# Moving the loads and stores of x from SyncE's queue to ScalarE's, and a wait of VectorE behind the odd band's remainder

### What does this kernel compute?

```python
v = group_norm(x, 32 groups)                     # no affine part
f = relu(einsum('nchw,oc->nohw', v, W_conv) + b_conv)     # 512 -> 128 channels
g = relu(v.mean((2, 3)) @ W_conv.T + b_conv)     # one number per image and channel
kern1 = ((g * wk + bk) * wck + bck)              # 5x5 taps per image and channel
kern2 = ((g * wk2 + bk2) * wck2 + bck2)          # 3x3 taps, dilation 2
o1, o2 = depthwise(f, kern1), depthwise(f, kern2)
y = concat([W_fuse @ o1 + b_fuse, W_fuse @ o2 + b_fuse], channels)   # 128 -> 256 each
return x + y
```

### What was edited?

SyncE's loop keeps the turns. ScalarE's step issues a load behind its rounding of the even band and a store behind that of the odd band. In VectorE's step the wait for a load stands behind the odd band's remainder. On ScalarE the first image and the last but one are taken out of the loop.

```diff
@@ -218,6 +218,7 @@
         t_done = sem("t_done")
         windows_read = sem("windows_read")
         sp_paced = sem("sp_paced")
+        dve_paced = sem("dve_paced")
         odd_done = sem("odd_done")
         even_done = sem("even_done")
         oh_ready = sem("oh_ready")
@@ -247,6 +248,8 @@
 
         def y_no(g, h):
             return 2 * g + h + 1
+
+        START = 16 * (AHEAD - GROUPS)
 
         def loaded(n, j):
             return 16 * (group_no(n, j) - GROUPS + 1)
@@ -282,7 +285,6 @@
 
                 sp.wait_ge(x_loaded, loaded(1, k - GROUPS))
 
-            START = 16 * (AHEAD - GROUPS)
             sp.sem_inc(y_stored, START)
 
             def transpose(g, j, first=False):
@@ -296,47 +298,13 @@
                 sp.dma_start_transpose(ft[:, sl, :, :].rearrange("p a (q c) -> p (a q) c", c=CM),
                                        fp[:, :, :].rearrange("p a m -> p (a m)")).then_inc(t_done, 16)
 
-            def store(k, loads=True, earlier=True):
-
-                sp.wait_ge(y_added, Y_START + y_no(k + 1, 1))
-                sp.sem_inc(sp_paced, 1)
-                if earlier:
-
-                    sp.wait_ge(y_stored, 16 * k + START)
-                    sp.sem_inc(sp_paced, 1)
-                    sp.wait_ge(x_loaded, 16 * k + START if loads else START + 16 * (CHUNKS - AHEAD))
-                    sp.sem_inc(sp_paced, 1)
-                sp.dma_start(out_chunks[k // GROUPS, :, :, bass.ds(k % GROUPS * CHUNK, CHUNK)],
-                             x_ring[:, :, bass.ds((k % RING) * CHUNK, CHUNK)]).then_inc(y_stored, 16)
-
-            def load_ahead(k):
-
-                m = k + AHEAD
-                sp.dma_start(x_ring[:, :, bass.ds((m % RING) * CHUNK, CHUNK)],
-                             x_chunks[m // GROUPS, :, :, bass.ds(m % GROUPS * CHUNK, CHUNK)]).then_inc(x_loaded, 16)
-
-            def step(n, j, plain):
-                g = group_no(n, j)
-                if plain or g + CONV_LEAD < CHUNKS:
-                    transpose(g + CONV_LEAD, j + CONV_LEAD)
-                if plain or g > 0:
-                    loads = plain or g - 1 < CHUNKS - AHEAD
-                    store(g - 1, loads, plain or g > 1)
-                    if loads:
-                        load_ahead(g - 1)
-
-            def image(n, plain):
-                for j in range(GROUPS):
-                    step(n, j, plain)
-
             for j in range(CONV_LEAD):
                 transpose(j, j, first=True)
-            image(0, False)
-            with sp.Fori(1, N - 2) as n:
-                image(n, True)
-            image(N - 2, False)
-            image(N - 1, False)
-            store(CHUNKS - 1, loads=False)
+            with sp.Fori(0, N - 1) as n:
+                for j in range(GROUPS):
+                    transpose(group_no(n, j) + CONV_LEAD, j + CONV_LEAD)
+            for j in range(GROUPS - CONV_LEAD):
+                transpose(group_no(N - 1, j) + CONV_LEAD, j + CONV_LEAD)
             sp.wait_ge(y_stored, START + 16 * CHUNKS)
 
         @block.gpsimd
@@ -529,6 +497,23 @@
                 nc.scalar.activation(o_hi[:, :, to, :], band_columns(b), ACT.Copy,
                                      scale=o_scale[:, 0:1]).then_inc(oh_ready, 1)
 
+            def load_ahead(k):
+
+                m = k + AHEAD
+                if isinstance(k, int) and k == 0:
+                    act.wait_ge(y_added, Y_START + y_no(0, 1))
+                act.wait_ge(y_stored, 16 * k + START)
+                act.wait_ge(x_loaded, 16 * k + START)
+                act.dma_start(x_ring[:, :, bass.ds((m % RING) * CHUNK, CHUNK)],
+                              x_chunks[m // GROUPS, :, :, bass.ds(m % GROUPS * CHUNK, CHUNK)]).then_inc(x_loaded, 16)
+
+            def store(k):
+
+                act.wait_ge(y_added, Y_START + y_no(k + 1, 1))
+                act.wait_ge(y_stored, 16 * k + START)
+                act.dma_start(out_chunks[k // GROUPS, :, :, bass.ds(k % GROUPS * CHUNK, CHUNK)],
+                              x_ring[:, :, bass.ds((k % RING) * CHUNK, CHUNK)]).then_inc(y_stored, 16)
+
             def step(n, j, here, there, final=False):
                 g = group_no(n, j)
                 lead, rounds = g + CONV_LEAD, not (final and j + ROUND_LEAD >= GROUPS)
@@ -536,8 +521,12 @@
                 at = ahead(j, ROUND_LEAD, here, there)
                 act.wait_ge(even_done, g + 1)
                 round_band(even_bank, EVEN)
+                if not isinstance(g, int) or 2 <= g < CHUNKS - AHEAD + 2:
+                    load_ahead(g - 2)
                 act.wait_ge(odd_done, g + 1)
                 round_band(odd_bank, ODD)
+                if not isinstance(g, int) or g >= 2:
+                    store(g - 2)
                 if j == NORM_FROM and not final:
                     square_deviations(n + 1)
                 if rounds:
@@ -579,14 +568,18 @@
             make_f(1)
             make_gf(1)
             round_f(1)
-            with act.Fori(0, N - 1) as n:
+            image(0, False)
+            with act.Fori(1, N - 2) as n:
                 image(n, False)
+            image(N - 2, False)
             image(N - 1, True)
 
             act.wait_ge(even_done, CHUNKS + 1)
             act.wait_ge(y_done, y_no(CHUNKS - 1, 1))
             nc.scalar.activation(o_hi[:, :, EVEN, 0:SEAM], band_columns(even_bank)[:, :, 0:SEAM],
                                  ACT.Copy, scale=o_scale[:, 0:1]).then_inc(oh_ready, 1)
+            store(CHUNKS - 2)
+            store(CHUNKS - 1)
 
         @block.vector
         def _(dve):
@@ -741,10 +734,11 @@
                 if norms and j == NORM_FROM:
                     norm_deviations(n + 1)
                 rest_of_band(even_bank, EVEN, even_split(g))
+                rest_of_band(odd_bank, ODD, odd_split(g))
                 if stats_on:
 
                     dve.wait_ge(x_loaded, loaded(image_ahead, k))
-                rest_of_band(odd_bank, ODD, odd_split(g))
+                    dve.sem_inc(dve_paced, 1)
                 if norms and j == NORM_FROM:
                     norm_variance(n + 1)
                 if stats_on:
```

### What did one profiled run look like?

The page is one execution under the profiler, slowest core; times in us unless marked ns, Lnnn a source line. Parts: engine busy times, 40 slices in busy tenths (PEclk is TensorE's granted clock), DMA queues, the critical chain, the costliest instruction groups (busy, mean ns, idle before and its releaser), DMA issues.

```text
span 1968.1 us, 56953 instructions
## 1 busy us (share of the span) xinstructions
PE 1772.9 (90%) x19630; PEld 1549.0 (79%) x19630; DVE 1358.3 (69%) x2200; ACT 1269.1 (64%) x2179; POOL 1477.3 (75%) x1485
## 2 busy tenths in 40 slices
PE   1889999999999999999999999999999999999997
PEld 1777788787788877887877887887887877888886
DVE  7567677766677666676676676666777666777654
ACT  1656666666666666666666666666666666666673
POOL 5777777777777777777777877777777778777783
PEclk9999999999999999999999999999999999999999
DMA  7689999999989899899999999989999899999866
GB/s 243 167 232 267 267 270 279 276 260 266 267 260 300 257 263 271 260 263 290 269 270 264 263 270 283 265 260 268 264 290 265 261 270 263 262 299 266 262 186 195
DMA packets 646003, 514.49 MB, mean 261 GB/s; under 512 B 416224, under 2 KB 645856, under 8 KB 645984
## 3 DMA queue, kind: packets, MB, share of 16 engines
q1 hardware_dynamic: 645984, 514.25, 90.0%
HBM read 205.92 MB, written 205.52 MB: 209 GB/s over the span
## 4 chain that ended last, share of the span: by engine, by line
DMA 35%; PE 19%; POOL 16%; SPq 10%; issue 10%; ACT 5%; DVE 3%; POOLq 1%; ACTq 1%; DVEq 0%
DMA x_ring<-in_x_dram 34%; POOL x_lo L373 7%; POOL fp L380 6%; SPq L296 4%; PE y_banks L793 4%; SPq L309 3%; ACT x_hi L505 3%; PE y_banks L794 3%; PE y_banks L795 3%; POOL wn L410 2%; PE even_bank L848 2%; ACT fp L526 2%; DVE o_lo L720 2%; PE even_bank L849 2%; PE even_bank L850 2%
## 5 line engine op out<-in xcount | busy, mean ns | idle before, releaser
L373 POOL TENSOR_TENSOR x_lo<-x_ring,x_hi 128x448 fp32r<-128x448 f32 x896 | 928.9, 1067 | 315.8 <-ACT x_hi L505 315.6
L730 DVE SCALAR_TENSOR_TENSOR x_ring<-y_banks,bfuse,x_ring 128x896 f32 (+3 forms) x512 | 521.4, 1029 | 247.6 <-PE y_banks L795 245.2
L610 DVE BATCH_NORM_STATS2 stats<-x_ring 128x6 f32 (+1 forms) x896 | 512.7, 613 | 2.0 <-DMA x_ring<-in_x_dram 2.0
L380 POOL TENSOR_TENSOR fp<-f_pair,fp 128x896 f16<-128x896 f32 x224 | 425.8, 1901 | 92.2 <-ACT fp L526 92.2
L793 PE MATMUL y_banks<-o_hi,wfuse_hi 128*128 128x448 f32 x898 | 365.5, 407 | 87.7 <-DVE o_lo L720 85.1
L505 ACT ACTIVATE x_hi<-x_ring 128x448 fp32r (+1 forms) x896 | 444.1, 568 | 0.0
L848 PE MATMUL even_bank<-band_hi,ft 128*128 128x96 f16 (+3 forms) x3136 | 412.4, 204 | 34.9 <-DMA ft<-fp 34.9
L849 PE MATMUL even_bank<-band_lo,ft 128*128 128x96 f16 (+3 forms) x3136 | 409.9, 203 | 0.0
L850 PE MATMUL even_bank<-band_hi,ft 128*128 128x96 f16 (+3 forms) x3136 | 407.9, 202 | 0.0
L529 ACT ACTIVATE o_hi<-even_bank,o_scale 128x448 fp32r<-128x448 f32 x224 | 141.8, 633 | 411.7 <-PE even_bank L850 407.5
L848 PEld LDWEIGHTS even_bank<-band_hi,ft 128*128 128x128 f16 x3136 | 301.0, 99 | 131.5 <-issue 84.1
(11 more groups left out here) (106 smaller groups left out, 2723.8 us busy)
## 6 DMA issues: line engine op xcount, KB each, us to landing
x_ring<-in_x_dram SPq DMA_DIRECT2D x224, 896.0 KB, 6.4
out_dram<-x_ring SPq DMA_DIRECT2D x224, 896.0 KB, 4.7
ft<-fp SPq DMA_TRANSPOSE x224, 4.0
wconv_raw<-in_L_conv_W_conv_dram SPq DMA_DIRECT2D x1, 256.0 KB
wfuse_raw<-in_L_conv_W_fuse_dram SPq DMA_DIRECT2D x1, 128.0 KB
bfuse<-in_L_conv_b_fuse_dram SPq DMA_DIRECT2D x2, 0.5 KB
taps_row<-in_L_conv_wck_dram SPq DMA_DIRECT2D x2, 0.0 KB
taps_row<-in_L_conv_bck_dram SPq DMA_DIRECT2D x2, 0.0 KB
```

What stands on the lines that cost most here:

```text
L373: pool.tensor_tensor(x_lo[:, s, t, 0:CHUNK], x_ring[:, t, bass.ds(at, CHUNK)], x_hi[:, s, t, 0:CHUNK].bitcast(F32), ALU.subtract).then_inc ...
L380: pool.tensor_tensor(fp[:, 1, :], f_all, fp[:, 0, :], ALU.subtract).then_inc(fl_ready, 1)
L610: ins = nc.vector.bn_stats(stats[:, t, bass.ds(BN * k, BN)], x_ring[:, t, bass.ds(at, CHUNK)])
L730: ins = nc.vector.scalar_tensor_tensor(xs, y_halves[:, h, :, lo:hi], bfuse[:, h:h + 1], xs, ALU.add, ALU.add)
```

### What were the times without the change?

| what | value |
|---|---|
| median of 3 runs | 1969.35 us (1968.22 to 1969.76) |
| the profiled execution's own time | 1969.91 us |
| its span | 1968.1 us |
| PE busy | 1772.9 us (90%) |
| POOL (GpSimd) busy | 1477.3 us (75%) |
| DVE (VectorE) busy | 1358.3 us (69%) |
| ACT (ScalarE) busy | 1269.1 us (64%) |
| q1, the share of 16 DMA engines' span | 90.0% |
| chain that ended last | DMA 35%, PE 19%, POOL 16%, SPq 10%, issue 10%, ACT 5%, DVE 3% |
| time to landing, median | load 6.4 us, store 4.7 us, turn 4.0 us |

### Did it help?

The kernel now needs 37.4% more time.

The changed kernel takes 2701.51 us (median of 4 runs, 2692.96 to 2730.21) against 1969.55 us before: a ratio of 1.374, 95% interval 1.364 to 1.385. It is slower by 732 us, 3.3 us in each of the 224 steps. The profiled execution took 2692.96 us.

A forecast was written before the change was run, and what follows sets the result against it. The prediction held that no engine is full all the time and that waiting between engines bounds the loop. Its sum was 1969 - 85 of PE's wait + 30 for ScalarE's issues, about 1914 us, range 1850 to 1985.

The forecast's parts named there:

- VectorE's wait for the load ahead of the odd band's remainder: VectorE stands 217.9 us for loads of x before the odd band's remainder; the change was to remove this wait.
- PE's wait for that remainder before the fuse matmuls: PE stands 85.1 us for the odd band's remainder before the fuse matmuls; the change was to remove this.
- up to 85 us: Gain term: at most about 85 us of PE's wait before the fuse matmuls removed.
- the load would go out sooner and land in time: Load issued behind ScalarE's even rounding, some 4 us sooner, more than VectorE's mean wait of 1.0 us.
- the two issues in ScalarE's stream: Two DMA issues added to ScalarE, 0.8 us a step, 175 us over 224 steps; 30 us reach the end.
- The step that failed: On SyncE's queue, turns no longer stand behind a store that waits for a load; no size given.
- The way to slower: Loads and stores share DMA engines with the turn: 0.3 us later each, 67 us in all; slower given 0.22.
- ScalarE's 175 us: Cost of the two added DMA issues in ScalarE's stream over 224 steps; fully on the path, about 2010 us.

### Why was the prediction wrong?

The forecast was 1914 us (1850 to 1985), faster at 0.70; measured were 2701.5 us.

The main cause: on ScalarE's queue the load and the store of x go out ahead of the turn, the transposing DMA that brings f, the convolution's result, to the band matmuls, or together with it, and no longer behind it. The turn's time to landing goes from 4.0 to 7.8 us in the median, and from 4.1 to 8.5 us in the mean of the 224 turns. The turn is a link of the loop turn, rounding of f (0.95 us), remainder of f (1.9 us), next turn, for f goes through one buffer. Before, that loop needed some 7.2 us (4.0 + 0.95 + 1.9, and 0.36 between the links, as in the changed kernel's chain), of 8.8 us that a step took in the mean of the whole span. So it had some 1.5 us to spare in the mean, and nothing in quick steps: in the kernel before, from the first of these turns to the next but one there are 14.41 us, 7.2 us a step:

```profile
1001.84 1.30 SPq L296 DMA_TRANSPOSE ft<-fp  x1
...
1016.25 1.44 SPq L296 DMA_TRANSPOSE ft<-fp  x1
```

After, the chain that ended last is this loop for 92% of the span (turn 69%, remainder of f 15%, rounding of f 8%), and a step takes 12.1 us. With the store alone put back on SyncE's queue behind the turn, and the load left on ScalarE's, the kernel took 2142.3 us and the turn 6.1 us: 559 of the 732 us go with the store's return behind the turn. With load and store both on SyncE's one queue, the load just ahead of the turn and the store behind it, the kernel took 2206.2 us and the turn again 6.1 us.

Point by point:

- That VectorE's wait for the load ahead of the odd band's remainder, and PE's wait for that remainder before the fuse matmuls, would go: right. 217.9 us of waiting for loads became none there, and PE's idle time before the fuse fell from 87.7 to 4.6 us.
- That this is worth up to 85 us: mis-sized. With VectorE's wait moved alone, all DMAs as before, the kernel took 1957.2 us, 13 us less than before. The saved time came back as a wait for the load ahead of the statistics of x (347.8 us) and for the turn (342.2 us on ScalarE, 144.5 before).
- That the load would go out sooner and land in time: right. It landed in 5.2 us, and VectorE's waits for loads came to 2.3 us in all.
- That the two issues in ScalarE's stream cost about 30 us at the end: not seen. They take 0.40 us each, and issuing on ScalarE's queue has 0% of the chain that ended last.
- The step that failed: "The turns no longer stand behind a store that waits for a load" was booked as a gain, without a price for the turn's own landing. In the kernel before it was the store and the load that stood behind the turn, since one queue issued turn, store, load in this order, and the turn landed in 4.0 us. Taken out of that order they delay it to 7.8 us, and ScalarE, which waited 144.5 us before the rounding of f, waits 951.7 us there for turns.
- The way to slower named the right loop with a term of a tenth of its size: "were each turn to land 0.3 us later". It was 3.8 us later in the median, and no row stood behind the 0.3. Its sum doesn't come out either: with ScalarE's 175 us fully on the path, 1969 - 85 + 175 + 67 is 2126 us and not 2010. The rows read ahead had the material for a larger term: a turn of 4.0 us, DMA engines busy for 90%, and 1.8 MB of load and store in each step that the one queue kept behind it.

In the changed kernel itself the load and the store are often issued before the turn (1.63 and 0.07 us before in one step, the store in 133 of the 224), and then nearly all of their bytes go ahead: in the 3.8 us from that turn's issue at 1024.19 us the engines moved 758 packets of x's queue and 24 of the turn's. Such turns landed in 7.7 us in the median. In 88 steps the store followed the turn by less than 0.8 us, and the turn landed in 9.8 us. With only the load just ahead, the turn landed in 6.1 us on one queue and on two. What holds the turn's first packets back while earlier data drains isn't shown.

How a store issued behind the turn can delay it was seen with load and store moved behind the rounding of x, still on ScalarE's queue (2369.4 us). There the store followed three turns by 1.12, 0.64 and 0.24 us, and they landed in 4.94, 7.93 and 10.31 us; for three microseconds of the second turn the two queues moved equal counts, 176 packets of x to 181 of the turn, 177 to 179 and 93 to 91. The turn's packets are a seventh of the size, so in the first two it moved 0.05 MB a us where it moves 0.28 alone. The Trainium skill's page "DMA: Bandwidth & Descriptors", section "Queues, rings and completion order", says that a DMA engine takes turns between the queues that have work, a packet at a time; these rows agree, if one of the profile's packets is taken as the unit, and no run shows that it is. Other microseconds don't have equal counts (118 to 211 in the next). Nor is sharing all: from 1016 to 1019 us, with both queues at work, the changed kernel moved 0.18, 0.18 and 0.20 MB a us in all, where x alone had 0.37 from 1013 to 1014 us. Why the bytes fall, and what the second queue costs apart from the order that it allows, stays open.

A kernel in which the turn is wholly issued before store and load, on two queues, had turns of 4.0 us; but there ScalarE waited 1343.8 us ahead of its even rounding, where that wait stands, so its time of 2707.4 us shows nothing of the queue.

### What carries over to other kernels?

A queue that issues several kinds of DMA is also an order of service. Before a transfer is moved to another queue, look for the small, latency-bound transfer that it used to follow, and work out what a loop through that one costs if it must stand behind the large transfer, or share the engines with its larger packets. The time to landing of each kind of DMA, beside the slack of the loop that it is in, says more here than an engine's waits: PE's 85 us and VectorE's 218 us of waiting looked like the prize, and 13 us of it was real.

### What did the runs show of the hardware?

- With load and store moved behind the rounding of x on the second queue, equal counts of packets of two queues were moved in three successive microseconds, whatever their size: 176, 177 and 93 of 1.8 KB to 181, 179 and 91 of 256 bytes. In the next it was 118 to 211.
- In that kernel a turn landed in 4.3 us in the median where 0.9 MB of store followed the start of its issue by 0.8 us or more, and in 7.6 us where it followed by less.
- Issuing a turn takes SyncE 1.5 us in the median before, 3.5 us with a load just ahead of it in the same queue, and 4.0 us in the changed kernel, with load and store on the other queue.
- PE's granted clock fell from a mean of 0.984 to 0.886. In the stretch from 1008.5 to 1011.5 us, right after a turn that was 10.7 us on its way, it was 0.50, the 1.2 GHz level; in the 11.5 us before, PE had been busy for 7.4 us at 0.95. Since PE holds 1% of the chain, that isn't what the time went to.
